# Attention scores from float32r parts, with two heads in the two row halves of TensorE

**Profile.** How to read it: one execution, slowest core, us unless ns; L and a number is a source line. 1 busy time by engine, 2 the same in 40 slices (tenths; PEclk the granted TensorE clock), 3 DMA queues, 4 the chain that set the end, 5 groups by cost and what they waited for, 6 DMA issues and landing times.

```text
span 3759.2 us, 67446 instructions
## 1 busy us (share of the span) xinstructions
PE 3533.6 (94%) x22170; PEld 2697.4 (72%) x22170; DVE 2070.0 (55%) x3183; ACT 1481.9 (39%) x2674; POOL 953.0 (25%) x1137
## 2 busy tenths in 40 slices
PE   6899999999999999999999999968779999999976
PEld 5799999999999999999999999846553333333324
DVE  4544444444444444444444444446777777777746
ACT  2222222222222222222222222223417877777864
POOL 2222222222222222222222222213451222222204
PEclk9999999999999999999999999978879999999988
DMA  1200000000000000000000000110000000000001
GB/s 68 75 16 28 18 15 21 25 15 17 29 15 17 27 18 17 27 18 17 27 18 15 28 18 15 57 35 0 1 0 1 2 1 1 1 1 1 1 1 45
DMA packets 27276, 70.70 MB, mean 19 GB/s; under 512 B 4752, under 2 KB 9552, under 8 KB 22704
## 3 DMA queue, kind: packets, MB, share of 16 engines
q1 hardware_dynamic: 26608, 67.56, 5.3%
q10 hardware_dynamic: 576, 2.10, 0.1%
HBM read 60.99 MB, written 8.39 MB: 18 GB/s over the span
## 4 chain that ended last, share of the span: by engine, by line
PE 88%; issue 3%; DVE 3%; ACT 3%; POOL 2%; DMA 0%; DVEq 0%; ACTq 0%; POOLq 0%; SPq 0%
PE psum L629 19%; PE psum L614 19%; PE psum L687 10%; PE psum L1480 6%; PE psum L1441 6%; PE psum L390 6%; PE psum L1412 5%; PE psum L707 3%; PE psum L673 3%; PE psum L709 3%; PE psum L668 3%; PE psum L659 1%; PE psum L366 1%; PE psum L1399 1%; ACT pp L1520 1%
## 5 line engine op out<-in xcount | busy, mean ns | idle before, releaser
L1562 DVE TENSOR_REDUCE m<-psum 128x1 f32<-128x1024 f32 x512 | 603.0, 1220 | 206.5 <-PE psum L1412 206.4
L1520 ACT ACTIVATE pp<-psum 128x512 f32<-128x512 f32 x1024 | 558.5, 599 | 146.3 <-PE psum L1480 132.1
L772 ACT ACTIVATE kvt<-psum 128x512 f32<-128x512 f32 x256 | 153.5, 599 | 1077.8 <-PE psum L629 1077.8
L867 DVE SCALAR_TENSOR_TENSOR y<-gate,at 128x512 f32<-128x512 f32 x128 | 168.7, 1318 | 640.4 <-ACT at L788 640.4
L860 DVE TENSOR_TENSOR x<-psum,x 128x512 f32<-128x512 f32 x512 | 352.0, 689 | 208.3 <-PE psum L687 205.3
L629 PE MATMUL psum<-w_hi,xa_hi 128*128 128x256 f32 x2048 | 392.2, 293 | 0.0
L1480 PE MATMUL psum<-qst,kst 98*128 98x512 bf16 x1024 | 358.2, 386 | 18.9 <-ACT pp L1520 17.3
L1480 PEld LDWEIGHTS psum<-qst,kst 98*128 98x128 bf16 x1024 | 95.2, 97 | 377.6 <-ACT pp L1520 337.4
L902 POOL TENSOR_TENSOR w_lo<-w_raw,w_hi 128x512 fp32r<-128x512 f32 x131 | 169.2, 1305 | 761.2 <-ACT w_hi L742 761.2
L629 PEld LDWEIGHTS psum<-w_hi,xa_hi 128*128 128x128 f32 x2048 | 314.0, 190 | 22.1
L629 PE MATMUL psum<-w_lo,xa_hi 128*128 128x256 f32 x2048 | 327.2, 281 | 0.0
(11 more groups left out here) (239 smaller groups left out, 5988.1 us busy)
## 6 DMA issues: line engine op xcount, KB each, us to landing
w_raw<-in_w_heads SPq DMA_DIRECT2D x33, 1024.0 KB, 4.7
ow_raw<-in_ow_heads SPq DMA_DIRECT2D x32, 256.0 KB, 2.6
x<-in_x SPq DMA_DIRECT2D x4, 1024.0 KB, 14.1
dt_tab<-in_decay SPq DMA_DIRECT2D x32, 128.0 KB, 2.0
x_kept<-x SPq DMA_DIRECT2D x1, 4096.0 KB, 16.1
x_in<-x_kept SPq DMA_DIRECT2D x4, 1024.0 KB, 9.1
out_x<-x SPq DMA_DIRECT2D x2, 2048.0 KB, 7.3
stage<-in_wqkv SPq DMA_DIRECT2D x1, 1536.0 KB, 7.6
```

The costliest lines, as they stand in the source:

```text
L867: dve.scalar_tensor_tensor(y1[:, :], gate[:, :], 1.0, at[:, :], ALU.add, ALU.mult)\
L1520: act.activation(pp[:, 4 * (st % 2) + i, :], ST[i % 2][:, :], ACT.Exp, scale=0.25)\
L1562: dve.tensor_reduce(m1[:, i // TB, i % TB:i % TB + 1], SB[i % 2].rearrange("p h n -> p (h n)"), AX, ALU.max).then_inc(sem("max_read"), 1)
```

**Timings so far.**

| | before |
|---|---|
| median of three runs | 3760.26 us |
| span of the profiled execution | 3759.2 us |
| TensorE busy | 3533.6 us (94%) |
| VectorE busy | 2070.0 us (55%) |
| ScalarE busy | 1481.9 us (39%) |
| GpSimd busy | 953.0 us (25%) |
| from 3300 to 3400 us, inside attention: TensorE, VectorE, ScalarE busy | 97.44, 74.33, 79.28 of 100 us |
| granted TensorE clock there | 1.00 |

**Computes.**

```python
q = _rope(xq, cos, sin)
k = jnp.repeat(_rope(xk, cos, sin), REP, axis=2)
v = jnp.repeat(xv, REP, axis=2)
scores = jnp.einsum('bqhd,bkhd->bhqk', q, k) / jnp.sqrt(jnp.float32(D))
probs = jax.nn.softmax(scores.astype(jnp.float32), axis=-1)
out = jnp.einsum('bhqk,bkhd->bqhd', probs, v).reshape(B, S, E)
```

**Patch.** Each operand of a score was six bf16 pieces of 16 features, 96 rows of the array; it becomes three float32r pieces, 48 rows (50 with the two rows of the maxima). The stacks of the two heads of a unit lie in rows 0 to 63 and 64 to 127 of one tensor. Beside each score matmul for an exponential, in one row half, stands one for the maxima of the other head, in the other row half. The stacks are turned as 128x128 f32 tiles, four at a time, so that the queries of a unit take two groups of four where they took two groups of eight, and the keys two where they took one group of eight; all turns stand directly ahead of the values. GpSimd splits into pieces with 2 operations for the keys and 3 for a pair of query heads, instead of 7.

```diff
 REP = H // KV
 QK = H + KV
-NSPLIT = 6
-KS = NSPLIT * HD
+KS = 3 * HD
...
-        qs = sb("qs", [P, 2, TB, 2, KS], BF16, where=tctx)
-        ks = sb("ks", [P, TB, KS], BF16, where=tctx)
-        qst = sb("qst", [P, 4, 2, TB * P], BF16, where=tctx)
-        kst = sb("kst", [P, 2, TB * P], BF16, where=tctx)
+        qs = sb("qs", [P, 2, TB, P], F32R, where=tctx)
+        ks = sb("ks", [P, TB, P], F32R, where=tctx)
+        qst = sb("qst", [P, 4, TB * P], F32R, where=tctx)
+        kst = sb("kst", [P, 2, TB * P], F32R, where=tctx)
...
-        TRB = TR[:, :].bitcast(BF16)
         SPAN = 2 * TB * 2
         UNITS = 4 * KV
-        TURNS = 5
+        TURNS = 6
         PAIR = 2
+        TH = TB // 2
         def at_step(st, offset, every):
             return (st - offset) // every if (st - offset) % every == 0 else None
-        def stacks_done(kv, d, j):
-            return 10 * kv + TURNS * (d // 2) + 2 + 2 * (d % 2) + j
+        def stacks_done(kv, d, h):
+            return 2 * TURNS * kv + TURNS * (d // 2) + 2 + 2 * (d % 2) + h + 1
+        def rows(j, n):
+            return slice(HALF * j, HALF * j + n)
         def walk(chain, eng, steps, step):
...
-            def keys(kv, e):
+            def keys(kv, e, h):
                 n = 2 * kv + e
                 if not exists(n, 2 * KV):
                     return
-                if not fixed_below(n, 1):
-                    pe.wait_ge(sem("stack_sb"), TURNS * n)
+                if h == 1:
+                    pe.wait_ge(sem("stack_sb"), TURNS * n + 1)
+                elif not fixed_below(n, 1):
+                    pe.wait_ge(sem("nmt_ready"), 2 * n - 1)
                 pe.wait_ge(sem("k_stacked"), n + 1)
-                for t in range(TB):
-                    mm = pe.transpose(TRB[0:KS, t * P:(t + 1) * P], ks[:, t, :], identb[:, :])
+                for t in range(TH):
+                    mm = pe.transpose(TR[:, t * P:(t + 1) * P], ks[:, h * TH + t, :].bitcast(F32), ident[:, :])
                 mm.then_inc(sem("stack_ps"), 1)
-            def queries(kv, d, j):
+            def queries(kv, d, h):
                 u = 4 * kv + d
                 if not exists(u, UNITS):
                     return
-                if j == 0 or fixed_below(u, 1):
-                    pe.wait_ge(sem("stack_sb"), stacks_done(kv, d, j) - 1)
+                if h == 1 or d % 2 == 0 or fixed_below(u, 2):
+                    pe.wait_ge(sem("stack_sb"), stacks_done(kv, d, h) - 1)
                 else:
-                    pe.wait_ge(sem("nmt_ready"), u)
+                    pe.wait_ge(sem("nmt_ready"), u - 1)
                 pe.wait_ge(sem("q_stacked"), u + 1)
-                for t in range(TB):
-                    mm = pe.transpose(TRB[0:KS, t * P:(t + 1) * P], qs[:, d % 2, t, j, :], identb[:, :])
+                for t in range(TH):
+                    mm = pe.transpose(TR[:, t * P:(t + 1) * P], qs[:, d % 2, h * TH + t, :].bitcast(F32), ident[:, :])
                 mm.then_inc(sem("stack_ps"), 1)
...
+            def score(kv, d, t, i):
                 u = 4 * kv + d
                 if not exists(u, UNITS):
                     return
-                j, t, hf = i // (2 * TB), i // 2 % TB, i % 2
-                if i % (2 * TB) == 0:
-                    pe.wait_ge(sem("stack_sb"), stacks_done(kv, d, j))
-                if hf == 0 and not fixed_below(16 * u + i // 2, 2):
-                    pe.wait_ge(sem("max_read"), 16 * u + (i // 2 - 1))
-                mm = pe.matmul(SB[t % 2][:, hf, :], qst[0:KS, d % 4, j, t * P:(t + 1) * P],
-                               kst[0:KS, d // 2 % 2, hf * 512:(hf + 1) * 512], start=True, stop=True)
+                n, hf = i // 2, i % 2
+                j = 1 - n
+                if t == 0 and i == 0:
+                    pe.wait_ge(sem("stack_sb"), stacks_done(kv, d, 1))
+                if hf == 0 and not fixed_below(16 * u + 2 * t + n, 2):
+                    pe.wait_ge(sem("max_read"), 16 * u + (2 * t + n - 1))
+                mm = pe.matmul(SB[n][:, hf, :], qst[rows(j, KS), d % 4, t * P:(t + 1) * P],
+                               kst[rows(j, KS), d // 2 % 2, hf * 512:(hf + 1) * 512], start=True, stop=True)
                 if hf == 1:
                     mm.then_inc(sem("score2"), 1)
...
-                pe.transpose(TRB[0:2 * PAIR * TB, 0:P], nm[:, :, :].rearrange("p a c -> p (a c)"), identb[:, :])\
+                pe.transpose(TR[0:2 * PAIR * TB, 0:P], nm[:, :, :].rearrange("p a c -> p (a c)").bitcast(F32), ident[:, :])\
...
+            def turns(kv, st):
+                for h, offset in ((0, -16), (1, -15)):
+                    if (e := at_step(st, offset, 16)) is not None:
+                        keys(kv, e, h)
+                for h, offset in ((0, -14), (1, -13)):
+                    if (d := at_step(st, offset, TB)) is not None:
+                        queries(kv, d, h)
+                if (d := at_step(st, 12, TB)) is not None:
+                    turn_out(kv, d)
+                if (d := at_step(st, -3, TB)) is not None:
+                    maxima(kv, d)
             def step(kv, st):
-                if (e := at_step(st, -15, 16)) is not None:
-                    keys(kv, e)
                 g, d, kt = SPAN * kv + st, st // TB, st % TB
                 runs = exists(g, SPAN * KV)
                 if runs and kt == 0:
                     pe.wait_ge(sem("rows_in"), 32 * (4 * kv + d + 1))
                 for i in range(4):
                     if i == 2:
-                        for j, offset in ((0, -14), (1, -10)):
-                            if (dq := at_step(st, offset, TB)) is not None:
-                                queries(kv, dq, j)
+                        turns(kv, st)
                         values(kv, st - 1)
                     if runs:
                         if not fixed_below(4 * g + i, 2):
                             pe.wait_ge(sem("probs"), 4 * g + (i - 1))
                         j, hf = i // 2, i % 2
-                        pe.matmul(ST[i % 2][:, :], kst[0:KS + 2, d // 2 % 2, kt * P:(kt + 1) * P],
-                                  qst[0:KS + 2, d % 4, j, hf * 512:(hf + 1) * 512], start=True, stop=True)\
+                        pe.matmul(ST[i % 2][:, :], kst[rows(j, KS + 2), d // 2 % 2, kt * P:(kt + 1) * P],
+                                  qst[rows(j, KS + 2), d % 4, hf * 512:(hf + 1) * 512], start=True, stop=True)\
                           .then_inc(sem("score1"), 1)
-                    for n in ((), (), (0,), (1, 2, 3))[i]:
-                        score(kv, (st + 12) // TB, 4 * ((st + 12) % TB) + n)
-                if (d := at_step(st, 11, TB)) is not None:
-                    turn_out(kv, d)
-                if (d := at_step(st, -3, TB)) is not None:
-                    maxima(kv, d)
+                    score(kv, (st + 12) // TB, (st + 12) % TB, i)
             walk(None, pe, 0, step)
...
-                act.activation(kst[0:KS, e % 2, :], TRB[0:KS, :], ACT.Copy).then_inc(sem("stack_sb"), 1)
+                act.activation(kst[:, e % 2, h * 512:(h + 1) * 512], TR[:, :], ACT.Copy).then_inc(sem("stack_sb"), 1)
...
-                act.activation(qst[0:KS, d % 4, j, :], TRB[0:KS, :], ACT.Copy).then_inc(sem("stack_sb"), 1)
+                act.activation(qst[:, d % 4, h * 512:(h + 1) * 512], TR[:, :], ACT.Copy).then_inc(sem("stack_sb"), 1)
...
-                    for i in range(2 * pos, 2 * pos + 2):
-                        dve.wait_ge(sem("score2"), 16 * u + (i + 1))
-                        dve.tensor_reduce(m1[:, i // TB, i % TB:i % TB + 1], SB[i % 2].rearrange("p h n -> p (h n)"),
+                    for n in range(2):
+                        dve.wait_ge(sem("score2"), 16 * u + (2 * pos + n + 1))
+                        dve.tensor_reduce(m1[:, 1 - n, pos:pos + 1], SB[n].rearrange("p h n -> p (h n)"),
                                           AX, ALU.max).then_inc(sem("max_read"), 1)
...
-            def stack(src, res, row, order):
-                (h0, *hs), (m0, *ms), (l0,) = order
-                apart(pool, sem("apart_pool"))
-                chain(pool.tensor_copy(row(h0), src))
-                chain(pool.tensor_tensor(res, src, row(h0), ALU.subtract))
-                apart(pool, sem("apart_pool"))
-                chain(pool.tensor_copy(row(m0), res))
-                chain(pool.tensor_tensor(row(l0), res, row(m0), ALU.subtract))
-                for i, first in [(i, h0) for i in hs] + [(i, m0) for i in ms]:
-                    apart(pool, sem("apart_pool"))
-                    chain(pool.tensor_copy(row(i), row(first)))
...
-                    pool.wait_ge(sem("stack_ps"), TURNS * (n - 1) + 3 + 2 * pair)
-                stack(qk[:, t0:t0 + TB, bass.ds(kv * REP + PAIR * pair, PAIR), :], qr,
-                      lambda i: qs[:, pair, :, :, i * HD:(i + 1) * HD], ((0, 1, 4), (2, 3), (5,)))
+                    pool.wait_ge(sem("stack_ps"), TURNS * (n - 1) + 4 + 2 * pair)
```

(104 more changed lines are left out.)

**Forecast.** The prediction took a TensorE-ScalarE loop to close each attention step: 1.0 us for loads and partner plus 0.3 for turns, 1.3 us x 32 units = 40 us more, less about 4, gives 3796 us, range 3735 to 3850.

**After the run.** Slower: a run takes 3.4% more time than it did.

The changed kernel takes 3892.1 us (median of four runs, 3879.26 to 3898.74) against 3760.69 us: 1.0344 times the time before, 95% interval 1.0326 to 1.0363. The 131 us lie in attention: from the start of the first values matmul to the start of the last the timelines show 816.8 us before and 949.1 us after.

What follows compares the result with a forecast made beforehand.

Steps and rivals of the forecast that it cites:

- no removed matmul stands in the loop: Attention's TensorE-ScalarE loop, about 2.9 us: taking up to four score matmuls (about 0.9 us) off TensorE can't shorten the step below it.
- the rival in which TensorE's stream holds the step: Attention: TensorE's stream, not the loop, holds most steps; some 110 us saved, about 3650 us; any faster result got 0.24.
- 0.12 us per step for the float32r load and the partner: Attention step: weight load 188 ns against 100, and the second score's maxima partner delays the values; 1.0 us per unit.
- halves that don't overlap: Score pairs in attention: if the two row halves don't overlap, a step costs 0.22 us more, time nearer 3830 us.
- ScalarE's copies, put at nothing: ScalarE in attention: its shorter copies save nothing, since they fall in its gap during the values.
- 0.3 us per unit for the turns: Transposes just ahead of the values: four f32 groups per unit against about three and a half before add 0.3 us.
- The saving ahead of the first unit: Before attention's first unit: GpSimd's splitting into pieces gets shorter, about 4 us less.

**Why the prediction was wrong.**

The direction was right, the size was not: 36 us more were forecast, 131 measured, and 3892.1 us lies above the range of 3735 to 3850 us.

**The main cause.** What sets the end of a step of attention is a loop: values matmul, third score, third and fourth exponential on ScalarE, second score of the next step, values. The change took score work off TensorE that wasn't in this loop, and put three things into it: slower weight loads, more of the turns, and a wait for a late copy. By the traces, at full clock, the slower loads make 54 of the 131 us and the late copy 35; the turns alone make about 9, and the rest goes with a lower clock. Moving the copies ahead brought the kernel from 3892.1 to 3836.7 us; moving turns out of the loop as well, with every matmul kept, brought it to 3768.2; taking the slower loads out too, by bf16 operands (coarser scores), brought it to 3715.8, 45 us below the kernel before.

**The loop was right.** The step that no removed matmul stands in the loop was borne out: when the kernel before computed a quarter of the maxima's score columns, its plain step stayed at 2.88 us. It held less well for steps with turns, which got up to 0.44 us shorter, so the rival in which TensorE's stream holds the step, priced at 110 us, was true for those, and worth 34 us.

**The first step that failed in size: 0.12 us per step for the float32r load and the partner.** It was 0.21 us, 54 us over 256 steps instead of 31. One exposed load was counted. There are two: ahead of the second score, when the fourth exponential ends, and ahead of the third score, when the values end; each adds about 0.1 us (0.44 against 0.32 us from load to values, 0.53 against 0.43 us from third score to exponential). The partner, which the prediction blamed, costs nothing: both loads and both matmuls of a pair start within 0.01 us of each other. With bf16 operands the pairs stayed and the step was at 2.88 us; with both matmuls in one row half it was 3.33 us. (For halves that don't overlap the prediction added 0.22 us to a step and named 3830 us; on top of its 3796 us, 256 x 0.22 us gives 3852.)

The Trainium skill, page "TensorE: Matmul & The Clock Gate", section "Weight-path perf modes — Fast Weight Load (FWL) and DoubleRow", says that the fast weight load is on only where the input type is not FP32. It doesn't name float32r; the traces agree if float32r counts as FP32: its loads take 195 ns on average, against 97 ns for the bf16 loads of the kernel before.

**The step that failed most: ScalarE's copies, put at nothing.** The prediction looked at the copies for their length alone ("they fall in its gap during the values"), not for who waits for them. ScalarE makes them after the fourth exponential. The first score for the maxima of a unit now needs both halves of its queries, and the second half is turned one step ahead of it; before, it needed only the first half, turned two steps ahead. So it waits for the copy, and it stands ahead of the second score in TensorE's order. The step was 4.49 us, and 3.68 us with the copies ahead of the third exponential. Per unit, what goes beyond eight plain steps grew from (51.2 - 16 x 2.89) / 2 = 2.5 us to (57.3 - 16 x 3.10) / 2 = 3.9 us; with the early copies it was (55.1 - 16 x 3.10) / 2 = 2.75. That is 1.1 us a unit or 35 us for the copy; moved alone, it was worth 55 us with the clock that rose.

**The 0.3 us per unit for the turns came out by luck.** 2.75 us less the 2.5 us before is about 0.25. But the prediction's own prices give the other sign: four groups at 0.44 us are 1.8 us, two and a half at 0.64 and one at 0.44 before are 2.0. And the 0.44 us, the output's in the kernel before, didn't hold: directly ahead of the values four f32 transposes hold the chain for 0.65 us, no less than the eight bf16 ones. That they cost more all the same fits their place: the turns of keys and output, which stood at the start and the end of a step, now stand ahead of the values too. With the turns moved to the start of the step, a step with a turn took 3.09 us, no more than one without.

**A term that was missing: the clock.** Before, the granted clock was 1.00 from 2826 us, just after the first values began, to the end of attention. After, it was 0.95 in the main part and 0.50 at the end, where eight steps at 4.55 us instead of 3.10 cost some 12 us. In all, the longer steps at full clock leave some 33 of the 131 us, for which the prediction had no term. What part of this the clock costs wasn't measured by itself: the early copies shortened the steps by 35 us and the kernel by 55, while the clock in the main part rose to 0.99.

**The saving ahead of the first unit** was put at 4 us; the first values start at 2823.3 us instead of 2824.6, 1.4 us earlier. In the runs with the copies moved, with the turns moved and with both matmuls in one half, which split in the same way, they start between 2822.3 and 2825.8, so no saving is shown.

What stays open: why the clock falls where it does wasn't tested by itself. The type of the operands alone isn't it: with bf16 operands in the same 50 rows the last steps ran at 0.50 too, at 4.18 us.

**What to carry to other kernels.**

Where two engines hand tiles to each other through two banks, write the loop down link by link, from trace times, before counting the work of either engine; work outside it was nearly free here (some 166 us of score work taken from the kernel before gave 34 us), and a weight load that stood bare in it lengthened each round by about what the load itself had grown, 0.1 us at each of two places. Put turns and copies where the engine waits anyway: here the same transposes cost 0.7 us a step ahead of the values and nothing at the start of the step. And ask of each copy who needs it next and what stands behind that reader in its engine's order.

**What the runs showed of the hardware that was not expected.**

Two row halves ran side by side: two matmuls of 512 float32r columns and their weight loads start within 0.01 us of each other, and a second pair follows 0.33 us after the first (3313.04 and 3313.37). In one half the matmuls follow one another at 0.23 us. The 0.33 us goes with the float32r load and not with the pairing: with bf16 operands a second pair follows at 0.23 us (3303.12 and 3303.35), and in one half the first float32r matmul after a bare load is also 0.34 us ahead of the next (3325.77 and 3326.11).

TensorE's clock fell to 1.2 GHz in stretches where TensorE was nearly always busy. With both matmuls of a pair in one half of 48 or 50 rows, in the longest of four runs, TensorE was busy for 1054 of 1074 us and the granted clock was 0.77; the kernel before, busy for 771 of 788 us with 96 to 98 rows, had 1.00. At the end of attention, with lone matmuls of 50 rows, the changed kernel was at 0.50 and busy for 32.9 of 36 us; the kernel before, with 98 rows, was busy for only 24.3 of 32 us and had 1.00. Timeline of the changed kernel there (TensorE alone):

```profile
3744.68 1.93 PE L1448 MATMUL psum<-pp,vst 128*32 128x512 f32 x8
...
3749.24 1.93 PE L1448 MATMUL psum<-pp,vst 128*32 128x512 f32 x8
```

The values take 1.93 us, 1.07 before the fall. The half clock itself raises the busy share, so the shares are not quite alike. But in the kernel with both matmuls in one half TensorE was busy for 56.4 of 57.5 us at 1.00 (3308.5 to 3366 us) before the clock fell, no less than the 771 of 788 us of the kernel before, which kept 1.00: a busy TensorE was no warrant for the full clock here. The Trainium skill, page "TensorE: Matmul & The Clock Gate", section "What's actually happening", says that the clock follows how busy the array has been of late; the engine's busy time in the profile does not foretell it in these runs, and the measurement decides.
